# First norm's moments and powers in portions, layer 0's output bias added during the feed-forward, twelve zero matmuls, and the experts' first rows loaded ahead of a row-maximum store

## The diff under test

Tiles 4 to 15 of the first norm are handled as 4 to 7 and 8 to 15, in moments, power and standardisation. The addition of layer 0's output bias to all of X moves on GpSimd from behind the last zeroing of the stacks to layer 0's feed-forward, once the dispatch is done. The multiplications of zeros at the start of step 1 are 12 in place of 16. The first two groups of the experts' rows are loaded by a new plan item at step 15, u = 6, ahead of that unit's row-maximum store, in place of behind step 15. VectorE computes the places of a group behind the first weights and rows of the group, not ahead of them. Layer 1's rank matmul uses bank M1 in place of M0.

```diff
@@ -163,7 +163,7 @@
             if t == 0 and u < 2:
                 plan += [("xt", i) for i in ((1,), (2, 3))[u]]
             if t == 1 and u == 0:
-                plan += [("warm", "S1", 16), ("cum",), ("keys",)]
+                plan += [("warm", "S1", 12), ("cum",), ("keys",)]
             if t == 2 and u == 11:
                 plan.append(("rw",))
             if t == 3 and u == 6:
@@ -234,6 +234,8 @@
             if u == 5:
                 add("ott", d)
                 layer1("po", e)
+            if t == MOE_AFTER and u == 6:
+                plan.append(("rows",))
             if u == 6:
                 add("oev", d)
                 add("mxt", b, 0)
@@ -313,7 +315,7 @@
     if kind in ("py", "po", "px", "pl"):
         return [(f"M{item[2] % 2}", item)]
     if kind == "rank":
-        return [("M0", item)]
+        return [("M1", item)]
     if kind == "moe":
         return [(n, item) for n in MOE_BANKS]
     if kind == "ffn":
@@ -657,6 +659,8 @@
                         mrow(*item[1:])
                     if item[0] == "xz":
                         zero_rows(item[1])
+                    if item[0] == "rows":
+                        first_rows()
                     if item[0] == "ans":
                         answers(item[1])
 
@@ -678,14 +682,19 @@
                 sp.dma_start(E_X[g % 2][:, 0:n, :],
                              xs[P * GRP * g:P * (GRP * g + n)].rearrange("(j p) c -> p j c", p=P)).then_inc(xs_in[g % 2], 16)
 
+            def first_rows():
+
+                sp.wait_ge(scat_w, 16 * 2 * NT)
+                for g in range(2):
+                    load_group(g)
+
             def answers(tc):
                 sp.dma_start(Y[:, 4 * tc:4 * tc + 4].rearrange("p i k c -> p i (k c)"),
                              yt[1:1 + 2 * NT * P].rearrange("(i p k) c -> p i (k c)", p=P, k=2)[:, 4 * tc:4 * tc + 4])\
                   .then_inc(back_in[tc], 16)
 
             def moe():
-                sp.wait_ge(scat_w, 16 * 2 * NT)
-                for g in range(NGRP):
+                for g in range(2, NGRP):
                     load_group(g)
                 for i in range(4):
                     sp.wait_ge(yt_w[i], 16 * ((NTILE - i + 3) // 4))
@@ -727,7 +736,7 @@
 
             def rsqrt(tiles, done):
                 pool.tensor_scalar(vpe[:, tiles], mv[:, tiles, 1], EPS, 1.0, ALU.add, ALU.mult).then_inc(pstep, 1)
-                pool.wait_ge(pstep, 2 if tiles.start == 0 else 3)
+                pool.wait_ge(pstep, {0: 2, 4: 3, 8: 4}[tiles.start])
                 pool.tensor_tensor(rstd[:, tiles], vpe[:, tiles], mhalf[:, tiles], ALU.pow).then_inc(done, 1)
 
             zeros(0)
@@ -737,12 +746,12 @@
             pool.wait_ge(xn_ok, 4)
             zeros(1)
             pool.wait_ge(mv_ok, 1)
-            rsqrt(slice(4, NT), rstd_ok)
+            rsqrt(slice(4, 8), rstd_ok)
+            pool.wait_ge(mv_ok, 2)
+            rsqrt(slice(8, NT), rstd_ok)
             pool.wait_ge(xn_ok, NT)
             zeros(2)
             zeros(3)
-            pool.wait_ge(wo_in, 16 * 2)
-            pool.tensor_tensor(X[:], X[:], bob[0][:, None, :].broadcast_to((P, NT, C)), ALU.add).then_inc(xbo_ok, 1)
 
             pool.dma_start(WP[1][:], wp_d[1]).then_inc(f_in, 16)
             pool.dma_start(bvb[1][:, 0:NKV * HD], down_rows("L1_attn_bv", NKV * HD)).then_inc(f_in, 16)
@@ -825,7 +834,15 @@
                     pool.indirect_dma_start(yt, bass.IndirectOffsetOnAxis(ap=EI[:, j // GRP % 3, j % GRP:j % GRP + 1], axis=0),
                                             E_Y[j % 4], None).then_inc(yt_w[j % 4], 16)
 
+            def bias0():
+
+                pool.wait_ge(wo_in, 16 * 2)
+                pool.wait_ge(xd_ok, NB)
+                pool.tensor_tensor(X[:], X[:], bob[0][:, None, :].broadcast_to((P, NT, C)), ALU.add).then_inc(xbo_ok, 1)
+
             for item in plan:
+                if item[0] == "ffn":
+                    bias0()
                 if item[0] == "msk":
                     mask(*item[1:])
                 if item[0] == "gm":
@@ -1095,8 +1112,9 @@
                 dve.wait_ge(rstd0_ok, 1)
                 standardise(range(4))
                 dve.wait_ge(x_in, 16)
-                moments(range(4, NT), mv_ok)
-                dve.wait_ge(mv_ok, 1)
+                moments(range(4, 8), mv_ok)
+                moments(range(8, NT), mv_ok)
+                dve.wait_ge(mv_ok, 2)
                 dve.wait_ge(k_in, 16)
                 dve.wait_ge(id_in, 16)
                 dve.tensor_copy(XI[:, :, C], K[:, CO_TOK:CO_TOK + NT])
@@ -1105,7 +1123,9 @@
                 last.then_inc(const_ok, 1)
                 low(0, 0)
                 dve.wait_ge(rstd_ok, 1)
-                standardise(range(4, NT))
+                standardise(range(4, 8))
+                dve.wait_ge(rstd_ok, 2)
+                standardise(range(8, NT))
 
             def top2():
 
@@ -1321,8 +1341,8 @@
             def slots_a():
 
 
-                await_full(dve, "M0", ("rank",))
-                dve.tensor_copy(cumt, bank["M0"][:, 0:(NT + 1) * E1].rearrange("p (i e) -> p i e", e=E1)).then_inc(cum_ok, 1)
+                await_full(dve, "M1", ("rank",))
+                dve.tensor_copy(cumt, bank["M1"][:, 0:(NT + 1) * E1].rearrange("p (i e) -> p i e", e=E1)).then_inc(cum_ok, 1)
                 dve.wait_ge(cum_ok, 1)
                 many = cmp[:, 0:NT, :].rearrange("p j e -> p (j e)").rearrange("p (e j) -> p e j", e=E1)
                 link(dve.tensor_tensor(many, cumt[:, NT, :, None].broadcast_to((P, E1, NT)),
@@ -1407,9 +1427,9 @@
                 ats = []
                 for j in range(NTILE):
                     ats.append(dve.value_load(home[0:1, j:j + 1], min_val=expert_home(0), max_val=expert_home(E1 - 1)))
+                    weights(j, ats[j])
                     if j % GRP == 0:
                         places(j // GRP)
-                    weights(j, ats[j])
                     if j >= 2:
                         evict(j - 2, ats[j - 2])
                 for j in range(NTILE - 2, NTILE):
@@ -1751,14 +1771,14 @@
 
             def rank():
 
-                await_free(pe, "M0", ("rank",))
+                await_free(pe, "M1", ("rank",))
                 pe.wait_ge(selx_ok, 1)
-                o = M0[:, 0:(NT + 1) * E1].rearrange("p (i e) -> p i e", e=E1)
+                o = M1[:, 0:(NT + 1) * E1].rearrange("p (i e) -> p i e", e=E1)
                 mm(o[:, 0:1, :], trib[:], selb[:, 0:1, :], start=True, stop=True)
                 for i in range(NT):
                     mm(o[:, i + 1:, :], oneb[:], selb[:, i:i + 1, :].broadcast_to((P, NT - i, E1)), start=(i == 0), stop=False,
                        skip_group_check=True)
-                mm(o[:, 1:, :], trib[:], selb[:, 1:, :], start=False, stop=True, skip_group_check=True).then_inc(full["M0"], 1)
+                mm(o[:, 1:, :], trib[:], selb[:, 1:, :], start=False, stop=True, skip_group_check=True).then_inc(full["M1"], 1)
 
             def moe():
 
```

## The computation

```python
xn = _layernorm(x)
x = x + L0_attn(xn, Wq, bq, Wk, bk, Wv, bv, Wo, bo) + L0_ffn(xn, Wr, W1, b1, W2, b2)
xn = _layernorm(x)
x = x + L1_attn(xn, ...) + L1_ffn(xn, ...)

# attention (both layers; layer 1 rotates q and k first)
scores = where(causal, q @ k.T / sqrt(8), -inf); out = softmax(scores) @ v @ Wo + bo
# L0_ffn: top 2 of softmax(x @ Wr); pos = cumsum(onehot) - onehot; kept while pos < 40
h = relu(buf @ W1[e] + b1[e]); y = h @ W2[e] + b2[e]
# L1_ffn: logits = norm(x) * ln_scale + ln_bias, @ router_w.T + router_b; top 2, softmax of the two
h = gelu(x @ up_w[e].T + up_b[e]) @ down_w[e].T + down_b[e]; out += gate * h
```

## The kernel as it stood

| | before |
|---|---|
| median of 3 runs | 489.29 us (489.16 to 491.45) |
| profiled execution's own time | 488.85 us |
| its span in the profile | 487.1 us |
| TensorE busy | 443.3 us (91%) |
| VectorE busy | 317.0 us (65%) |
| ScalarE busy | 240.2 us (49%) |
| GpSimd busy | 188.0 us (39%) |
| mean granted TensorE clock | 0.975 |
| granted clock, tenths, slices 1 to 5 of 40 (12.2 us each) | 9, 9, 8, 5, 9 |
| chain that ended last, by engine | TensorE 65%, VectorE 12%, DMA 9%, issue 5%, ScalarE 4% |

### Profiler output for the unedited kernel

The page is one execution under the profiler, slowest core; times in us unless marked ns, Lnnn a source line. Parts: engine busy times, 40 slices in busy tenths (PEclk is TensorE's granted clock), DMA queues, the critical chain, the costliest instruction groups (busy, mean ns, idle before and its releaser), DMA issues.

```text
span 487.1 us, 10025 instructions
## 1 busy us (share of the span) xinstructions
PE 443.3 (91%) x3323; PEld 304.5 (63%) x3325; DVE 317.0 (65%) x956; ACT 240.2 (49%) x565; POOL 188.0 (39%) x234
## 2 busy tenths in 40 slices
PE   7778899998989999999999998999988999999985
PEld 3444446665656667565665655556548999988642
DVE  4674770107668778776876789767655777765664
ACT  2421355455655655555554544445454555554662
POOL 6580121003353453553636441657611544445000
PEclk9985999999999999999999999999998999999998
DMA  5454452434464573642256443143241221211242
GB/s 175 125 120 137 125 135 61 112 86 129 139 151 128 133 177 119 140 116 65 87 161 191 153 138 93 41 130 93 68 126 54 58 75 54 80 44 34 62 130 89
DMA packets 55216, 52.76 MB, mean 108 GB/s; under 512 B 5312, under 2 KB 50000, under 8 KB 55168
## 3 DMA queue, kind: packets, MB, share of 16 engines
q1 hardware_dynamic: 44208, 35.12, 26.2%
q10 hardware_dynamic: 8528, 12.03, 8.7%
q0 software_dynamic: 2432, 5.01, 3.4%
HBM read 33.09 MB, written 19.04 MB: 107 GB/s over the span
## 4 chain that ended last, share of the span: by engine, by line
PE 65%; DVE 12%; DMA 9%; issue 5%; ACT 4%; SPq 2%; POOL 1%; ACTq 0%; DVEq 0%
PE ps_P L1652 7%; PE ps_N L1783 6%; PE ps_N L1585 5%; PE ps_P L1793 3%; PE ps_M L1793 3%; PE ps_N L1591 3%; DVE NM L1163 3%; PE ps_M L1824 3%; PE ps_S L1616 3%; PE ps_S L1783 3%; PE ps_M L1695 3%; PE ps_N L1596 3%; DMA scm<-MS 3%; PE ps_S L1630 2%; PE ps_P L1686 2%
## 5 line engine op out<-in xcount | busy, mean ns | idle before, releaser
L907 ACT ACTIVATE PT<-ps_S 128x512 f32<-128x512 f32 x192 | 112.6, 593 | 111.1 <-PE ps_S L1630 67.4
L1163 DVE TENSOR_REDUCE NM<-ps_N 128x2 f32<-128x512 f32 (+1 forms) x192 | 128.4, 682 | 50.9 <-PE ps_N L1591 32.5
L759 POOL TENSOR_SCALAR_AFFINE_SELECT PT<-PT 128x512 f32<-128x512 f32 x80 | 51.1, 663 | 128.1 <-ACT PT L907 128.1
L1585 PE MATMUL ps_N<-maskb,identb 128*128 128x256 bf16 (+1 forms) x192 | 61.0, 318 | 3.5 <-DVE NM L1163 2.2
L825 POOL DMA_INDIRECT yt<-LATE,EI x39 | 38.5, 987 | 57.0 <-DVE LATE L1403 47.7
L1652 PE MATMUL ps_P<-PT,VA 128*16 128x256 f32 (+1 forms) x1024 | 54.0, 328 | 0.4 <-ACT PT L907 0.4
L1591 PE MATMUL ps_N<-NS 96*128 96x512 f32 x96 | 51.1, 537 | 0.0
L1596 PE MATMUL ps_N<-NS 96*128 96x256 f32 (+1 forms) x128 | 49.4, 427 | 0.0
L1630 PE MATMUL ps_S<-NS 100*128 100x512 f32 (+1 forms) x96 | 46.3, 486 | 0.0
L1652 PEld LDWEIGHTS ps_P<-PT,VA 128*16 128x16 f32 x1024 | 23.3, 96 | 34.6 <-issue 20.8
L1009 ACT ACTIVATE LATE<-ps_N,ucol 128x128 f32<-128x128 f32 x104 | 29.7, 368 | 26.6 <-PE ps_N L1783 26.2
(11 more groups left out here) (196 smaller groups left out, 851.3 us busy)
## 6 DMA issues: line engine op xcount, KB each, us to landing
scr<-XQ SPq DMA_DIRECT2D x24, 256.0 KB
NS<-scr SPq DMA_DIRECT2D x64, 96.0 KB
ROT<-in_L_ffn_W SPq DMA_DIRECT2D x16, 256.0 KB, 3.1
EW<-in_moe ACTq DMA_DIRECT2D x8, 512.0 KB, 3.8
scr<-XQ SPq DMA_DIRECT2D x24, 128.0 KB
NS<-scr SPq DMA_DIRECT2D x8, 384.0 KB
TS<-scr ACTq DMA_DIRECT2D x8, 384.0 KB
TS<-scr ACTq DMA_DIRECT2D x32, 96.0 KB
```

The costliest lines, as they stand in the source:

```text
L759: last = pool.affine_select(out=v, in_=v, compare_op=ALU.is_ge, fill=0.0, base=0, pattern=[[0, 4], [1, P]], channel_multiplier=-1)
L907: act.activation(PT[:, n % NPT, r, :], bank[s][:], ACT.Exp, scale=SCALE).then_inc(exp_ok, 1)
L1163: dve.tensor_reduce(to, x, AX.X, ALU.max, negate=True).then_inc(nm_ok, 1)
L1585: mm(diag, identb[:], maskb[:, None, :].broadcast_to((P, many, P)), start=True, stop=False, skip_group_check=True)
```

## On the chip

Faster: a run takes 1.0% less time than it did.

| | before | changed |
|---|---|---|
| median | 489.15 us (20 runs) | 484.81 us (20 runs) |
| ratio to before, 95% interval | | 0.9896 (0.987 to 0.9922) |
| profiled execution, its span | 488.85, 487.1 us | 480.78, 479.0 us |
| mean granted TensorE clock in it | 0.975 | 0.992 |

What follows compares the result with a forecast made beforehand. TensorE was taken to bound most of the kernel (91% busy), the change acting where it waits. Gains of 0.9 + 2.0 + 2.6 = 5.5 us gave 483.8 us, set to 483.5 for the clock, range 479.8 to 486.3.

Steps and rivals of the forecast that it cites:

- The rows: Layer 1's experts: row loads issued in place of the store come 2.4 us earlier, weights' copy adds 0.2; 2.6 us gained.
- The bias: Routing, before the first row maxima: the cast is held up by GpSimd's addition; moving the addition returns 2.0 us.
- The portions: First norm: with tiles split, the first power is ready before VectorE finishes its constants; 0.9 us gained.
- The places: Start of layer 1's experts: the weights' copy, no longer behind the places, gains 0.2 us.
- The zeros: Start of step 1: TensorE waited for the count's operand behind them, so four fewer save nothing.
- The bank: Layer 1's rank matmul: its changed bank was counted as nothing.
- The clock: Slice at granted clock 0.5: may shorten as the gap behind the zeros closes, so 483.5 us instead of 483.8.
- The way to no gain: Behind the zeros: fewer hold the clock at 0.5 for another 12.2 us slice, costing about 6 us, ending at 489.8.

## Afterwards

### Why the prediction came out right, and which of its terms were wrong

The main cause of the gain is what was forecast: the rows of layer 1's experts, loaded ahead of a row-maximum store, and a cast that no longer stands behind GpSimd's addition. With the loads alone put back behind the store the kernel took 488.29 us, with the addition alone put back 488.16 us, in place of 484.81 (3.2 and 2.3 us more by the ratios to the kernel before in each session). Beside these two, a higher granted clock gave an estimated 2.6 us, part of it through these two, and the new order of the places took 2.9 us away. The forecast was 5.5 us for the sum and, with 0.3 us for the clock, 483.5 us; measured were 5.1 us by the ratio and a median of 484.81 us.

- **The rows, forecast 2.6 us: right.** In the kernel before, the sync engine issued the loads 2.44 us behind the place in its queue where the store stood, and TensorE waited 2.64 us for them; in the changed kernel it waits 0.58 us, and the stretch up to the issue is 2.62 us shorter. With the loads alone put back, the kernel took 488.29 us; TensorE waited 4.27 us in the trace of it, since the rows landed 4.22 us after their issue in place of 2.85. What the forecast left out is the clock behind the wait: the first eight up-multiplications took 2.04 us in the kernel before, 2.05 with the loads put back and 1.13 in the changed kernel.
- **The bias, forecast 2.0 us: right.** The cast of 32 elements took 2.25 us beside the addition and 0.18 us without it. With the addition put back it took 1.41 us, since the addition then began earlier against the router, and ended 0.04 us behind the addition, as it had before; so in that kernel the cast explains 1.2 us, and the kernel took 488.16 us. The addition beside layer 0's experts has no price that can be seen: VectorE waits there 6.32 us for TensorE. The section "Who interferes with whom" of the page "SBUF — State Buffer" of the Trainium skill says that GpSimd and a VectorE cast in a two-port mode contend for one pair of ports, which the one that comes first holds for its whole instruction; the ends, 0.04 us apart, agree with that. No run here shows in which mode this cast runs.
- **The portions, forecast 0.9 us: right as a local time, not to be seen in the whole.** First moments to last standardisation went from 9.21 to 8.15 us. With one portion put back it was 9.21 us again, yet the kernel took 483.96 us, no more than the changed kernel (0.6 us more by the ratios, inside the intervals). The stretch that follows, up to the copy of the router's outputs, took from 5.17 to 8.81 us in kernels with the portions that differ elsewhere; it was 8.81 us where the clock was at 0.50 from 24 to 32 us. That hides 1 us.
- **The places, forecast 0.2 us of gain inside the rows' term: wrong in sign.** The places are the rows to which a group's results are scattered; VectorE now computes them behind the group's first weights. The forecast looked at the first tile alone, where the copy of the first weights indeed comes 0.3 us earlier. In the loop over 39 tiles the new order costs 2.9 us: 84.34 us from the first turn to the last eviction, 81.44 us with the places put back ahead of the weights, while the change of order alone in the kernel before made the loop 85.80 us in place of 82.87 and the whole slower by 0.3% (ratio 1.0004 to 1.0059). The cost hangs on a register load that VectorE issues behind each eviction to find the next tile's weights. Where the places stand ahead of the eviction, the second of their two instructions waits for the first, so the eviction and the load go out later, and VectorE stands idle 0.47 us ahead of the next weights' copy. With the load issued ahead of the places, and these left where the change put them, the loop took 82.05 us, so 2.3 of the 2.9 us came back.
- **The zeros, forecast nothing: right for the whole, within 0.7 us for the path.** With 16 in the changed kernel it took 484.48 us. The first row maximum came 6.86 us behind the copy of the router's outputs there and 7.15 us with 12, where the zeros ran at a lower clock; with 20 zeros it came 7.40 us behind, and 7.59 with 16 at a low clock and the places moved. So the zeros can end last, which the forecast did not count on.
- **The bank, forecast nothing: open.** No run puts the rank matmul alone back into its old bank.
- **The clock, forecast 0.3 us: too little.** The kernel before was granted 0.5, so 1.2 GHz of the two levels 1.2 and 2.4, from about 36 to 49 us of the profiled execution, behind 1.56 us in which TensorE stood still; its mean from 32 to 52 us was 0.66, the changed kernel's 1.00. From the first row maximum to the experts of layer 0 it took 39.20 and 35.99 us, which is 3.2 us for the clock in that pair: in the four kernels whose clock stayed at its upper level there it took 35.98 to 36.00 us, and 38.50 to 39.05 us in the four that spent 10.2 us at 0.5, the one with the addition at its old place among them (38.61). Not every execution has this: the mean granted clock over the runs was 0.973 to 0.977 for the kernel before in the sessions of the experiments, 0.974 in the largest, and 0.983 for the changed kernel. A straight line through the times of the changed kernel's own runs has 2.9 us for each 0.01 of mean clock, so that difference is worth an estimated 2.6 us. The Trainium skill, page "TensorE: Matmul & The Clock Gate", Part 1, says that activity releases the clock; the runs agree: with 4 zeros (and the register load issued early), TensorE standing still for 2.03 us, the mean from 32 to 52 us was 0.68, and with 20 zeros 1.00. In the five kernels in which TensorE stood still behind the zeros (0.10 to 2.03 us) that mean was 0.66 to 0.74, in eight without a standstill there 0.83 to 1.00; but in a ninth, with 16 zeros and no standstill, it was 0.74, so this isn't the whole rule. With the same 12 zeros TensorE stood still in three kernels and not in four, so their number alone does not decide it either.

So the mechanisms of the two large terms were right, but the sum held because two errors offset each other, and that was luck: about 2.9 us lost in the loop, about 2.3 us more of clock than forecast. The way to no gain that the prediction named, a lower clock for fewer zeros, did not come about in the profiled execution, since the count's operand came 3.5 us earlier and the zeros ended only 0.7 us earlier.

### What to carry to other kernels

Judge a reordering in a loop by a middle iteration and not by the first: write down the chain from the eviction to the next weights, with every register load and every wait for one's own result in it. Issue a register load that an address depends on in a place where the engine waits for another engine anyway; here that took the loop from 84.34 to 78.44 us, and with the places in the same wait it took 75.91 us and the kernel 475.71 us, 2.7% below the kernel before (ratio 0.9681 to 0.977). Work off the path on GpSimd belongs where VectorE is waiting for another engine; beside a chain of small VectorE instructions it can hold one of them until its own end.

### What the runs showed of the hardware

- Where a register load on VectorE addresses the next copy, VectorE stood idle for 0.47 us ahead of that copy with the places in front, mostly for 0.15 to 0.17 us in tiles without them, and mostly for 0.35 to 0.42 us ahead of the eviction with the load issued early. The profile gives this time to issue; that it is the load's latency is inferred from the program. With the load moved into the wait for TensorE 5.9 us of the loop went, and with the places there too TensorE ran from tile to tile in 1.90 us.
- The clock fell behind the standstill that went before it, not in it: with 4 zeros TensorE stood still until 29.99 us, and the clock fell at 31.1 us (a mean of 0.88 from 28 to 32 us, 0.50 from 32 to 36 us); in the kernel before it stood still until 33.49 us, and the clock fell at 35.7 us. What a pause costs is to be looked for behind it.
- The same load of rows, issued in the same place, made TensorE wait between 0.58 and 2.02 us in different kernels. Over all kernels its first group took over 4 us to land in three (4.14, 4.22 and 4.50 us), and 2.78 to 3.36 us in the others. In those three one packet of 16 KB of the queue that the profile calls instruction started 0.91 to 2.04 us behind the issue; of the others only the kernel before had one then, and there the second group took 4.33 us. So a late landing of rows need not be the change's doing.
